# A graph network's convolutions: edge work split over two turns with four slots, bias rows filled ahead, GpSimd order eight scatters then eight gathers

**Trace summary.** How to read it: one execution, slowest core, us unless ns; L and a number is a source line. 1 busy time by engine, 2 the same in 40 slices (tenths; PEclk the granted TensorE clock), 3 DMA queues, 4 the chain that set the end, 5 groups by cost and what they waited for, 6 DMA issues and landing times. The chain is left out here.

```text
span 13733.1 us, 169020 instructions
## 1 busy us (share of the span) xinstructions
PE 6196.9 (45%) x33698; PEld 4945.4 (36%) x33699; DVE 7573.7 (55%) x17040; ACT 5077.8 (37%) x9192; POOL 8716.0 (63%) x8499
## 2 busy tenths in 40 slices
PE   1001666566656640155545554454555433443333
PEld 1000555555555530144434444444555111111111
DVE  3301665565556569655557774444666456555555
ACT  0000222233223235444445553333555344444444
POOL 5767777677777754577757767776777534444443
PEclk6555877777778765577777777777777656666666
DMA  8601555566666667554445655444666222222221
GB/s 229 156 3 30 196 186 184 194 230 223 205 215 228 228 204 246 180 180 169 164 161 193 205 173 167 171 165 158 217 213 201 70 83 81 75 71 78 76 78 56
DMA packets 1078440, 2176.83 MB, mean 159 GB/s; under 512 B 266761, under 2 KB 579505, under 8 KB 1078362
## 3 DMA queue, kind: packets, MB, share of 16 engines
q1 hardware_dynamic: 422708, 1237.00, 27.0%
q10 hardware_dynamic: 417318, 563.63, 12.2%
q0 software_dynamic: 238336, 375.36, 9.2%
HBM read 1466.85 MB, written 770.69 MB: 163 GB/s over the span
## 5 line engine op out<-in xcount | busy, mean ns | idle before, releaser
L1505 POOL DMA_INDIRECT node_sums<-m_result,m_place x2744 | 3087.3, 1125 | 1033.5 <-issue 729.0
L1495 POOL DMA_INDIRECT m_rows<-node_rows_a,m_idx x1176 | 1293.0, 1099 | 469.4 <-issue 340.9
L1536 PE MATMUL m_turn<-k_ident,m_rows 128*128 128x128 f32 x2744 | 558.4, 367 | 1718.1 <-DMA m_rows<-node_rows_b,m_idx 815.9
L1536 PEld LDWEIGHTS m_turn<-k_ident,m_rows 128*128 128x128 f32 x2744 | 433.6, 189 | 1819.5 <-issue 804.0
L1592 PE MATMUL m_turn<-k_ident,m_in_y 128*128 128x128 f32 x5488 | 859.5, 303 | 458.5 <-ACT m_nodeT L1619 292.5
L1495 POOL DMA_INDIRECT m_rows<-node_rows_b,m_idx x784 | 844.8, 1078 | 313.3 <-issue 223.3
L1975 DVE SCALAR_TENSOR_TENSOR m_acc<-m_out,m_scales,m_res_b 128x128 f32<-128x128 f32 (+1 forms) x2352 | 635.3, 342 | 532.4 <-PE m_out L1604 336.9
L1592 PEld LDWEIGHTS m_turn<-k_ident,m_in_y 128*128 128x128 f32 x5488 | 692.1, 156 | 585.3 <-ACT m_nodeT L1619 371.1
L1914 PE MATMUL m_gram<-m_y 128*128 128x129 f32 (+1 forms) x4800 | 685.7, 308 | 419.7 <-ACT m_y L1940 416.5
L1962 DVE SCALAR_TENSOR_TENSOR m_res_b<-m_in_sums,m_scales,m_res_b 128x128 f32<-128x128 f32 (+1 forms) x2352 | 631.5, 343 | 400.8 <-DMA m_in_sums<-node_sums 400.8
L1604 PE MATMUL m_out<-k_sage_r,m_nodeT 128*128 128x128 f32 x3136 | 556.1, 351 | 609.3 <-DVE m_z L2087 596.1
(11 more groups left out here) (282 smaller groups left out, 17665.1 us busy)
## 6 DMA issues: line engine op xcount, KB each, us to landing
m_in_sums<-node_sums SPq DMA_DIRECT2D x679, 512.0 KB
m_in_y<-node_rows_a SPq DMA_DIRECT2D x291, 512.0 KB
node_rows_a<-m_y ACTq DMA_DIRECT2D x194, 512.0 KB
m_in_x<-in_x_dram SPq DMA_DIRECT2D x194, 512.0 KB
m_in_y<-node_rows_b SPq DMA_DIRECT2D x194, 512.0 KB
node_rows_a<-m_o ACTq DMA_DIRECT2D x194, 512.0 KB
m_w_all<-edge_w SPq DMA_DIRECT2D x147, 512.0 KB, 7.6
node_sums<-deg_zero ACTq DMA_DIRECT2D x98, 512.0 KB
```

What stands on the lines that cost most here:

```text
L1495: pool.indirect_dma_start(self.rows[b][:, t, :], None, self.table[:, :], bass.IndirectOffsetOnAxis(self.idx[b][:, t:t + 1], 0)).then_inc(s ...
L1505: pool.indirect_dma_start(self.dram["node_sums"][:, :], bass.IndirectOffsetOnAxis(self.place[b][:, t:t + 1], 0), self.result[b][:, t, :], ...
L1536: mm = pe.transpose(self.turn_ps[i % 2][:, n * P:(n + 1) * P], self.rows[i // 2][:, H * (i % 2) + n, :], self.k["ident"][:, :])
```

**Starting point.**

| what | value |
|---|---|
| time, median of 3 runs | 13745.91 us (13736.06 to 13779.62) |
| the profiled execution: its own time, its span | 13734.86 us, 13733.1 us |
| POOL busy | 8716.0 us (63%), 8499 instructions |
| DVE busy | 7573.7 us (55%) |
| PE busy | 6196.9 us (45%) |
| ACT busy | 5077.8 us (37%) |
| bytes moved, mean rate | 2176.83 MB, 159 GB/s |

**Reference program.**

```python
def _gcn_conv(x, src, dst, ew, W, b):            # three times, each + residual, batch norm
    deg = segment_sum(ew2, dst2); dinv = where(deg > 0, rsqrt(deg), 0)
    norm = dinv[src2] * ew2 * dinv[dst2]         # self loops included
    return segment_sum(norm[:, None] * (x @ W)[src2], dst2) + b
def eve_conv(x, src, dst, ...):                  # twice
    m = relu(x @ wpool.T + bpool)[src]
    xmax, xmin = segment_max(m, dst), segment_min(m, dst)    # 0 where there is no edge
    eve = relu(wconv[0] * xmax + wconv[1] * xmin + bconv[0])
    return x @ wself.T + eve @ weve.T + bias
def sage_conv(x, src, dst, W_l, W_r, b):         # twice
    return segment_mean(x[src], dst) @ W_l.T + b + x @ W_r.T
x = layernorm(x + gcn(x)); x = layernorm(x + eve(x)); x = layernorm(x + sage(x)); x = layernorm(x + gat(x))
```

**Modification.** Edge work is split over two turns: a unit turns and scans its own two chunks and multiplies and writes the two of the unit before. Rows and results get four slots, and edges get PSUM banks of their own. One copy per chunk brings both the source and the destination indices, two chunks ahead, into one of eight slots. Per chunk GpSimd issues the eight scatters of the chunk four back, then the eight gathers of its own. Result rows now go out complete (with scale and bias), so each convolution has a sums array of its own, filled ahead with its bias row: eight fills stand where two were, and node units add the sums without scale or bias.

```diff
 degrees, ACT's queue:
-                with act.Fori(0, sh.node_chunks) as c:
-                    act.dma_start(dram["node_sums"][...].rearrange("(p j) f -> p j f", j=T), zero[:, :, :]).then_inc(zeroed, 16)
-                with act.Fori(0, sh.node_chunks) as c:
-                    act.dma_start(dram["gat_sums"][...].rearrange("(p j) f -> p j f", j=T), bias_rows[:, :, :]).then_inc(zeroed, 16)
+                for name, row in filled_rows.items():      # eight arrays
+                    with act.Fori(0, sh.node_chunks - 1) as c:
+                        act.dma_start(node_rows(dram[name], c, sh), spread_slots(row[:, :], [P, T, D])).then_inc(zeroed, 16)
...
+                act.wait_ge(zeroed, len(filled_rows) * 16 * sh.node_chunks)
 Conv:
-        self.rows = [self.sb(f"rows{b}", [P, T, D]) for b in range(2)]
-        self.idx = [self.sb(f"idx{b}", [P, T], I32) for b in range(2)]
-        self.place = [self.sb(f"place{b}", [P, T], I32) for b in range(2)]
-        self.result = [self.sb(f"result{b}", [P, T, D]) for b in range(2)]
+        self.rows = [self.sb(f"rows{b}", [P, T, D]) for b in range(4)]
+        self.idx = [self.sb(f"idx{b}", [P, 2 * T], I32) for b in range(8)]
+        self.result = [self.sb(f"result{b}", [P, T, D]) for b in range(4)]
 pool_program:
+        def copy_indices(c, s):
+            pool.tensor_copy(self.idx[s][:, :], k["edge_idx"][:, bass.ds(c, 1), :, :].rearrange("p o a t -> p (o a t)")).then_inc(self.slots, 1)
+        def gather(c, s):
+            b = s % 4
+            if used_before(c, 4):
+                pool.wait_ge(self.e_turned, 2 * c - 6)
+            pool.wait_ge(self.slots, c + 1)
+            for t in range(T):
+                pool.indirect_dma_start(self.rows[b][:, t, :], None, self.table[:, :], ...)
+        def scatter(c, s):
+            b = s % 4
+            pool.wait_ge(self.e_out_read, 2 * c + 2)
+            for t in range(T):
+                pool.indirect_dma_start(self.node_sums[:, :], ..., self.result[b][:, t, :], None, ...)
-            for b in range(halves // 2):
-                gather(2 * j + b, b, None if at_before is None else at_before + 2 * b + 2)
-                if at_before is not None:
-                    scatter(2 * j - 2 + b, b, at_before + 2 * b + 2)
+        def step(q, s):
+            c = 8 * q + s
+            if not isinstance(c, int) or c + 2 < sh.edge_chunks:
+                if used_before(c, 6):
+                    pool.wait_ge(self.scattered[(s + 2) % 4], ...)
+                copy_indices(c + 2, (s + 2) % 8)
+            if used_before(c, 4):
+                scatter(c - 4, (s + 4) % 8)
+            gather(c, s)
 edges (GCN; the others alike), TensorE and VectorE:
-        self.ph.turn_edges(pe, j, at, halves)
-        self.ph.multiply_edges(pe, at, halves, lambda i: pe.wait_ge(self.summed, 4 * j + i + 1), lambda i: self.sums[:, i, :], self.weight)
+        for i in range(4):
+            if i < halves:
+                self.ph.turn_half(pe, j, par, q, i, self.turn_free)
+            if i < back:
+                pe.wait_ge(self.summed, 4 * j + i - 3)
+                self.ph.multiply_half(pe, j - 1, i, self.sums[:, i, :], self.weight)
+        for i in range(4):
+            if i < halves:
+                self.weigh(dve, j, i)
+            if i < back:
+                result_of_tiles(dve, ph, par, q, i, self.scales, self.bias)    # four scalar_tensor_tensor per half
+            if i < halves:
+                dve.tensor_tensor_scan(self.sums[:, i, :], ...)
 GCN nodes, VectorE:
-            for t in range(T):
-                ins = dve.scalar_tensor_tensor(out=self.res_b[b][0:n, t, :], in0=ph.buf["sums"][b][0:n, t, :], ...)
+            dve.tensor_tensor(self.res_b[b][0:n, :, :], ph.buf[self.res][b][0:n, :, :], ph.buf["sums"][b][0:n, :, :], ALU.add)
```

More of the change, by code:

```diff
@@ L434, in degrees @@
         sums = [ph.sb(f"sums{b}", [2, CH]) for b in range(2)]
-        zero = ph.sb("zero", [P, T, D])
-        bias_rows = ph.sb("bias_rows", [P, T, D])
         w_tab = ph.sb("w_tab", [P, sh.edge_tiles])
         w_rows = ph.sb("w_rows", [P, groups, P])
[L439 to L443, removed]
+        n_cols = sh.node_chunks * T
+        both = [P, n_cols + sh.edge_tiles]
+        pos, root, dinv_all, lifted, root_tmp = (ph.sb(n, both) for n in ("pos", "root", "dinv_all", "lifted", "root_tmp"))
+        dinv = dinv_all[:, 0:n_cols]
         root_step = ph.sem("root_step")
@@ L1413, in ready, with nodes @@
     def ready(j):
-        at = slice(j + 1, j + 2) if isinstance(j, int) else bass.ds(j + 1, 1)
+        at = slice(j, j + 1) if isinstance(j, int) else bass.ds(j, 1)
         return eng.value_load(k["ready"][0:1, at], min_val=0, max_val=last)
-    def nodes(first, end, at, scattered):
+    def nodes(first, end, scattered):
         with eng.If(first < end):
             with eng.Fori(first, end) as m:
-                node_unit(m, m * 4 + at, scattered)
+                node_unit(m, scattered)
@@ L1421, in nodes, with slot_counts @@
         with eng.Else():
             pass
[L1424 to L1435, removed]
+    def slot_counts(par, q):
+        return [q, q, q, q] if par else [q, q, q - 1, q - 1]
@@ new lines, in unit @@
+    def unit(par, q):
+        j = 2 * q + par
+        edge_unit(j, par, q, 4, 4 if not isinstance(j, int) or j else 0)
+        if not isinstance(j, int) or j >= 2:
+            nodes(ready(j - 1), ready(j), slot_counts(par, q))
+    for q in range(2):
+        unit(0, q)
+        unit(1, q)
+    with eng.Fori(2, full // 2) as q:
+        unit(0, q)
+        unit(1, q)
+    edge_unit(full, 0, full // 2, 2, 4)
+    nodes(ready(full - 1), ready(full), slot_counts(0, full // 2))
+    edge_unit(full + 1, 1, full // 2, 0, 2)
@@ L1438, with wait_from, __init__ @@
+    all_slots = [(sh.edge_chunks + 3 - b) // 4 for b in range(4)]
+    nodes(ready(full), last, all_slots)
+    node_unit(last, all_slots)
+def wait_from(eng, sem, n):
+    if not isinstance(n, int) or n > 0:
+        eng.wait_ge(sem, n)
 class Conv(Phase):
-    def __init__(self, nc, name, k, dram, sh, table, out, streams):
+    def __init__(self, nc, name, k, dram, sh, table, sums, out, streams, turn_banks, out_banks):
         super().__init__(nc, name)
         self.k, self.dram, self.sh, self.table, self.out_dram, self.streams = k, dram, sh, table, out, streams
+        self.node_sums, self.turn_banks, self.out_banks = sums, turn_banks, out_banks
@@ L1495, in gather @@
                 pool.indirect_dma_start(self.rows[b][:, t, :], None, self.table[:, :],
[L1496 to L1502, removed]
+                                        bass.IndirectOffsetOnAxis(self.idx[s][:, t:t + 1], 0)).then_inc(self.gathered[b], 16)
@@ L1518, in pool_program @@
[L1518 to L1526, removed]
-    def turn_edges(self, pe, j, at, halves):
-        for i in range(halves):
-            if i % 2 == 0:
-                self.rows_landed(pe, j, i // 2)
-            if not isinstance(at, int) or at + i >= 2:
-                pe.wait_ge(self.turn_read, at + i - 1)
-            for n in range(H):
-                mm = pe.transpose(self.turn_ps[i % 2][:, n * P:(n + 1) * P], self.rows[i // 2][:, H * (i % 2) + n, :],
-                                  self.k["ident"][:, :])
-            mm.then_inc(self.turned, 1)
@@ new lines, in pool_program @@
+        copy_indices(0, 0)
+        copy_indices(1, 1)
+        whole = (sh.edge_chunks - 1) // 8
+        for s in range(8):
+            step(0, s)
+        with pool.Fori(1, whole) as q:
+            for s in range(8):
+                step(q, s)
+        for c in range(8 * whole, sh.edge_chunks):
+            step(c // 8, c % 8)
+        for c in range(sh.edge_chunks - 4, sh.edge_chunks):
+            scatter(c, c % 8)
+        for b in range(4):
+            pool.wait_ge(self.scattered[b], 16 * T * ((sh.edge_chunks + 3 - b) // 4))
@@ new lines, in turn_half, with multiply_half @@
+    def turn_half(self, pe, j, par, q, i, free):
+        b, g = 2 * par + i // 2, 4 * j + i
+        if i % 2 == 0:
+            pe.wait_ge(self.gathered[b], 16 * T * q + 16 * T)
+        wait_from(pe, free, g - self.turn_banks + 1)
+        bank = self.e_turn[i % self.turn_banks]
+        for n in range(H):
+            mm = pe.transpose(bank[:, n * P:(n + 1) * P], self.rows[b][:, H * (i % 2) + n, :], self.k["ident"][:, :])
+        mm.then_inc(self.e_turned, 1)
+    def multiply_half(self, pe, j, i, lhs, weight):
+        g = 4 * j + i
+        wait_from(pe, self.e_out_read, g - self.out_banks + 1)
+        bank = self.e_out[i % self.out_banks]
+        for n in range(H):
+            mm = pe.matmul(bank[:, n * D:(n + 1) * D], lhs[:, n * P:(n + 1) * P], weight[:, :], start=True, stop=True)
+        mm.then_inc(self.e_multiplied, 1)
@@ L1566, in load_nodes, with result_half, edge_out, result_free @@
+    def result_half(self, par, i):
+        return self.result[2 * par + i // 2][:, H * (i % 2):H * (i % 2) + H, :]
+    def edge_out(self, i):
```

(196 more changed lines are left out.)

403 lines of the change are left out of this document (160 added, 243 removed).

**Effect.** Run time went up by 0.62%.

The changed kernel takes 13827.89 us (median of 10 runs, 13815.62 to 13852.92) against 13746.73 us of the kernel before beside it (10 runs). The ratio is 1.0062, with a 95% interval from 1.0051 to 1.0073: slower by 0.6%. The profiled execution took 13839.17 us, its span 13837.4 us.

A forecast was written before the change was run, and what follows sets the result against it. GpSimd was taken to set the pace where the change acts. From 13746 us, 730 us saved on its path and 400 us of exposed fill added gave 13416, say 13420 us, between 13090 and 13800 us.

The forecast's parts named there:

- 730 us saved on GpSimd's path: GpSimd, seven convolutions: 591 us of index-copy waits, 77 us of the second copy and perhaps 60 us of other waits go.
- 400 us of fill exposed: Before the first convolution: eight fills instead of two end near 1700 us, past its old start at 1285 us, exposing about 400 us.
- four slots should save perhaps 60 us: GpSimd's waits for other engines, 132 us for results and 43 us for turned rows: four slots save perhaps 60 us.
- should keep up: DVE, busy only 60% in a GCN stretch, should keep up with a chunk some 2 us shorter.
- the strongest way to slower: Turns and node work pace a chunk, saved waits return as waits for results, fill alone counts: 14140 us; slower 0.18.
- The waits for index copies: GpSimd: 298 us ahead of scatters and 293 us ahead of gathers, 591 us, should vanish with copies two chunks ahead.
- The busy time of the copies: GpSimd: the 77 us of the second index copy should vanish.
- a floor that stays: GpSimd, seven convolutions: all 5488 indirect transfers stay; each scatter takes 1125 ns plus about 0.27 us of issue.

**Why the prediction was wrong.**

Predicted were 13420 us, from 730 us saved on GpSimd's path and 400 us of fill exposed. The kernel before takes 13746.73 us and the changed one 13827.89 us: the seven convolutions gained 358 us instead of 730, and the fill cost 465 us instead of 400.

- **Main cause of the outcome: the fill ahead of the convolutions.** Eight arrays of 100,000 rows are filled where two were, and the first convolution waits for all of them. It began at 1751 us instead of 1286 us, with the DMA engines at 280 to 287 GB/s and nothing else running at the end. With only two fills, and all else of the change kept, it began at 1295 us, and the kernel took 13396.71 us, 2.4% faster than before; that kernel leaves out the biases of six convolutions in rows that no edge reaches, so it shows the price and is no remedy. The prediction had this mechanism, and its size within 65 us: 400 us was forecast, 465 us measured. The fill alone exceeds the 358 us that the convolutions gained.

- **The step that failed: "four slots should save perhaps 60 us" of the waits for other engines.** They did not shrink from 175 to 115 us but grew to 861 us. That DVE "should keep up", since it was busy 60% of a GCN stretch, was read from a share of busy time, and from the GCN convolutions alone. It says nothing of the order in which engines wait for each other. The forecast named this as the strongest way to slower, with the saved waits coming back as waits for results, and gave slower 0.18. That came about: 653 us were saved on the index copies, and 686 us came back.

- **Where most of those waits came from.** 488 of the 861 us lie in the two EVE convolutions, 115 in the first and 373 in the second. The new order on PE puts a half's pool product behind the product of the unit before, and that product waits until DVE has emptied the only result bank. So DVE's result, PE's two products, ACT's step from the pool product to SBUF and DVE's scans became one ring of 9.0 us per half, in which DVE idles 4.6 us. The second EVE convolution went from 1336 to 1473 us, and DVE's waits ahead of the scans in it from 170 to 333 us. With the two PE steps swapped, and nothing else, a half took down to 4.3 us, these waits 111 us, this convolution 1256 us, and the kernel 13541.10 us, 1.4% faster than before. The kernel before did not have the ring: it scanned all four halves of a unit before it wrote any result.

- **The rest, another 373 us in the GCN and SAGE convolutions,** belongs for 204 us to GpSimd's order. With a chunk's eight scatters first, a scatter whose rows are not ready holds back gathers that could run. With the gathers first these waits fell to 169 us, and the kernel took 13662.29 us, 0.6% faster than before, with the second EVE convolution nearly unmoved at 1462 us. What the 169 us come from stays open.

- **What was right.** The waits for index copies, 591 us, went to nothing. The busy time of the copies fell by 62 us where 77 us were forecast.

- **A term that was missed.** The 5488 indirect transfers of the convolutions took 1110 ns each before and 1028 ns after, 448 us less. The forecast took this as a floor that stays. The gain lies almost wholly in the transfers that overlap DVE instructions with two SBUF inputs: what these took above the mean of all others fell from 759 to 315 us, as the last section shows. How far the kernel would have been behind without it, no run shows.

In sum: 653 us from copies and 448 us from shorter transfers, less 686 us of new waits and 47 us in issue and starts, leave 368 us (358 us by the stages' lengths), and the first stage takes 465 us more. With two fills and the swap of the PE steps together the kernel took 13080.83 us, 4.7% faster than before, again with the six biases left out. So the split over two turns gains, and the six fills and the order of two PE steps gave the gain away. The swap and the gathers-first order were not run together, and no run hides eight fills.

**What to carry to other kernels.**

When steps of two units are interleaved on an in-order engine, write down for each step what it waits for, and look for a ring through a single buffer: a step that feeds the busiest engine must not stand behind a step that waits for that engine. A fill that was hidden behind a stage is free only up to the end of that stage, so compare its bytes at the saturated rate with the stage's length before multiplying it. Busy shares tell whether an engine has room, and not whether the order lets it use the room.

**What the runs showed of the hardware.**

A fill whose source repeats one row of 512 bytes is slower beside other loads than one with rows of 4 KB. ACT's queue issues one fill of 100,000 rows in the times of the second column, which are start and length in us: the two fills of the kernel before, in pieces of 4 KB; the same two, in pieces of 512 bytes, in the changed kernel with two fills; and one of the eight in the changed kernel, with nothing beside it.

```profile
76.66 197.25 ACTq L500 DMA_DIRECT2D node_sums<-deg_zero  x98
274.27 239.96 ACTq L503 DMA_DIRECT2D gat_sums<-deg_bias_rows  x98
...
79.50 221.42 ACTq L499 DMA_DIRECT2D sums_gcn<-k_gcn_b  x97
304.13 279.07 ACTq L499 DMA_DIRECT2D sums_gat<-k_gat_b  x97
...
1386.90 177.43 ACTq L499 DMA_DIRECT2D sums_sage<-k_sage_b  x97
```

Beside the index loads the 512-byte fills took 12% and 16% longer; alone one took 177 us, at 285 GB/s. No run has a fill in 4 KB pieces alone. Page part of the kernel after on the transfers:

```profile
DMA packets 1863112, 2484.71 MB, mean 180 GB/s; under 512 B 276185, under 2 KB 1389185, under 8 KB 1862954
...
q10 hardware_dynamic: 1201622, 870.51, 21.3%
```

ACT's queue, q10, sent 784304 packets more than before for 307 MB more: eight fills in pieces of 512 bytes are 800000 packets, two in pieces of 4 KB were 25000. The Trainium skill, "DMA: Bandwidth & Descriptors", section "Specifications", puts the smallest transfer for full rate at 512 bytes. The 285 GB/s alone fits that, since the 4 KB fills reached 289 GB/s at best (100 to 200 us of the kernel before); the slower fills beside the index loads are not in that row.

An indirect transfer's time on GpSimd is not fixed. Its median was 950 ns for gathers and 980 ns for scatters in both kernels, and only the mean fell. Timeline of the kernel before in the first GCN convolution, POOL and DVE:

```profile
2101.05 1.28 DVE L1704 TENSOR_TENSOR_SCAN m_sums<-k_same_run,m_sums,m_hT 128x512 f32<-128x512 f32 x1 [0.28 <-DVE m_hT L1699]
2101.33 1.79 POOL L1505 DMA_INDIRECT node_sums<-m_result,m_place  x1 [0.30 <-issue]
2102.25 0.67 DVE L1699 TENSOR_TENSOR m_hT<-m_hT,m_w_all 128x512 f32<-128x512 f32 x1
...
2126.36 4.31 DVE L1962 SCALAR_TENSOR_TENSOR m_res_b<-m_in_sums,m_scales,m_res_b 128x128 f32<-128x128 f32 x16
2126.41 0.98 POOL L1505 DMA_INDIRECT node_sums<-m_result,m_place  x1 [0.30 <-issue]
2127.69 0.98 POOL L1505 DMA_INDIRECT node_sums<-m_result,m_place  x1 [0.31 <-issue]
```

One scatter took 1.79 us beside a DVE scan and a product that each read two SBUF tiles, and others kept to 0.98 us beside DVE sums that read two SBUF tiles as well. The whole timelines sort this out. A transfer is counted as beside a DVE instruction if the two overlap in time.

| 5488 transfers of the convolutions | before | after |
|---|---|---|
| beside a DVE instruction with two SBUF inputs | 2412 | 1807 |
| of these, over 1.3 us | 767 | 370 |
| their mean | 1.286 us | 1.145 us |
| all others: longest, mean | 1.04 us, 0.971 us | 1.02 us, 0.971 us |

No transfer took over 1.04 us without such a DVE instruction beside it; with one, about a third did before and a fifth after, up to 3.61 us. Above the mean of the others, the transfers of the first row took 759 us before and 315 us after, which is nearly all of the 448 us. The Trainium skill, "GPSIMD Engine Reference", section "Specifications", says that GpSimd shares its SBUF interfaces with VectorE and contends with instructions that have two SBUF inputs. The counts agree with that; why most of the transfers beside such an instruction kept close to their usual time, no run shows. DVE was busy 532 us less in the convolutions after the change.
